# Feed-forward stage of a two-layer decoder: inner tensors laid out block by block, 16-bit integers in place of GpSimd's rounding, ScalarE clears the next diagonal buffer

### What is the reference?

```python
def _L0_ffn_ref(x, w_gate, w_up, w_down):        # x is the layernorm of the residual, (32, 128, 128); I = 384
    def act_qdq(x):                              # one scale for the whole tensor
        qmax = 2.0 ** (ACT_BITS - 1) - 1.0       # ACT_BITS = 16
        scale = jnp.maximum(jnp.max(jnp.abs(x)) / qmax, 1e-12)
        return jnp.clip(jnp.round(x / scale), -qmax - 1.0, qmax) * scale
    def fixed_qdq_u16(x):
        scale = 1.0 / 65536.0
        return jnp.clip(jnp.round(x / scale), 0.0, 65535.0) * scale
    x = act_qdq(x)
    up = act_qdq(x @ lpbq_dequant(w_up).T)
    gate = act_qdq(x @ lpbq_dequant(w_gate).T)
    sig = fixed_qdq_u16(jax.nn.sigmoid(gate))
    gate = act_qdq(gate * sig)
    o = act_qdq(gate * up)
    return o @ lpbq_dequant(w_down).T
...
x = x + _L0_attn_ref(_layernorm(x), ...)             # ALiBi causal attention, 16 heads of 8
x = x + _L0_xattn_ref(ctx_1024, _layernorm(x), ...)  # cross attention, 16 heads of 64
x = x + _L0_ffn_ref(_layernorm(x), ...)              # the part that is changed
x = x + _L1_attn_ref(_layernorm(x), ...)             # windowed attention
x = x + _L1_xattn_ref(_layernorm(x), ctx_1024, ...)
x = x + _L1_ffn_ref(_layernorm(x), ...)              # 64 experts, 6 of them per token
```

### What does the change do?

`up` and `gate` are stored block after block, so that a block is one run of 1536 numbers, and a maximum gives one column in place of three. The rounded `gate`, sigmoid and `up` are kept as int16 or uint16 tiles, written with a conversion by ScalarE (`g16`, `up16`) and VectorE (`u16`). GpSimd keeps only the five maxima over partitions. The scaling of `gate` by its step moves into the sigmoid's scale and the later scales. The maximum and the scale of `gate` are made before those of `up`; input rounding is subtracted when ScalarE evicts the transpose. The projection down fills a whole bank with a block, and x is updated in one instruction per block. `k_diag1` is cleared in eight parts by ScalarE in pass 4. The loops are unrolled. Nothing outside the feed-forward and the clearing is changed.

```diff
-def over_blocks(engine, body):
-    body(0, 0)
-    body(1, 1)
-    with engine.Fori(1, QN // 2 - 1) as i:
-        body(2 * i, 0)
-        body(2 * i + 1, 1)
-    body(QN - 2, 0)
-    body(QN - 1, 1)
+BW = FT * QW
 def block(t, n):
-    view = t[:].rearrange("p (n k) -> p n k", n=FT)
-    return view[:, :, n * QW:(n + 1) * QW] if isinstance(n, int) else view[:, :, bass.ds(n * QW, QW)]
-def half(t, u):
-    return t[:, u, :].rearrange("p (n k) -> p n k", n=FT)
+    return t[:, n * BW:(n + 1) * BW]
...
     def round_inputs(g):
+        rows = m.rq[:, g % 2, :]
+        wait(dve, s.transposed, g - 1)
         for q in range(GB):
             b = GB * g + q
-            last = nc.vector.tensor_scalar(m.xw[:, q * C:(q + 1) * C], tok(m.x, b), one(m.rstd, b),
-                                           one(m.shift, b), ALU.mult, ALU.add)
+            last = nc.vector.tensor_scalar(rows[:, q * C:(q + 1) * C], tok(m.x, b), one(m.rstd, b), one(m.shift, b),
+                                           ALU.mult, ALU.add)
         last.then_inc(s.normed, 1)
         dve.wait_ge(s.normed, g + 1)
-        nc.vector.tensor_scalar(m.rq[:], m.xw[:], col(IX), MAGIC, ALU.mult, ALU.add).then_inc(s.input_sums, 1)
-        dve.wait_ge(s.input_sums, g + 1)
-        wait(dve, s.transposed, g)
-        nc.vector.tensor_scalar(m.rq2[:], m.rq[:], MAGIC, None, ALU.subtract).then_inc(s.rounded, 1)
-        dve.wait_ge(s.rounded, g + 1)
-    def group_max(g):
-        dve.wait_ge(s.copied, 2 * FT * (g + 1))
-        for t, src in ((0, m.up), (1, m.gate)):
-            at = t * 32 + FT * g
-            dst = m.amax[:, at:at + FT] if isinstance(g, int) else m.amax[:, bass.ds(at, FT)]
-            last = nc.vector.tensor_reduce(dst, block(src, g), AX.X, ALU.max, apply_absolute_value=True)
-        last.then_inc(s.reduced, 1)
+        nc.vector.tensor_scalar(rows, rows, col(IX), MAGIC, ALU.mult, ALU.add).then_inc(s.input_sums, 1)
+    def group_max(g, t):
+        dve.wait_ge(s.copied, 2 * FT * g + FT * (t + 1))
+        nc.vector.tensor_reduce(m.amax[:, G * t + g:G * t + g + 1], block((m.up, m.gate)[t], g), AX.X, ALU.max,
+                                apply_absolute_value=True).then_inc(s.reduced, 1)
     round_inputs(0)
     round_inputs(1)
-    with dve.Fori(0, G - 2) as g:
-        round_inputs(g + 2)
-        group_max(g)
-    group_max(G - 2)
-    group_max(G - 1)
-    dve.wait_ge(s.reduced, G)
-    scale_of(global_max(m.amax[:, 32:32 + FT * G], 1), col(SX), SG)
-    scale_of(global_max(m.amax[:, 0:FT * G], 2), col(SX), SU)
+    for g in range(G):
+        group_max(g, 0)
+        if g + 2 < G:
+            round_inputs(g + 2)
+        group_max(g, 1)
+    dve.wait_ge(s.reduced, 2 * G)
+    scale_of(global_max(m.amax[:, G:2 * G], 1), col(SX), SG)
     nc.vector.memset(m.tmp[:, 7:8], 0.0).then_inc(s.scaled, 1)
-    def gates(n, u):
+    scale_of(global_max(m.amax[:, 0:G], 2), col(SX), SU)
+    nc.vector.tensor_scalar(m.tmp[:, 5:6], col(SG), 1.0 / 65536.0, None, ALU.mult).then_inc(s.scaled, 1)
+    def round_sigmoid(n):
+        dve.wait_ge(s.sigmoids, n + 1)
+        nc.vector.tensor_scalar(m.u16[:, n % 2, :], m.sig[:, n % 2, :], 65536.0, None, ALU.mult)\
+            .then_inc(s.rounded_sigmoids, 1)
+    def gated(n):
+        dve.wait_ge(s.rounded_sigmoids, n + 1)
+        nc.vector.tensor_tensor(block(m.gate, n), m.g16[:, n % 3, :], m.u16[:, n % 2, :], ALU.mult).then_inc(s.products, 1)
+    def product_max(n):
+        dve.wait_ge(s.products, n + 1)
+        nc.vector.tensor_reduce(m.amax[:, 2 * G + n:2 * G + n + 1], block(m.gate, n % G), AX.X, ALU.max,
+                                apply_absolute_value=True).then_inc(s.reduced, 1)
+    for n in range(G):
+        round_sigmoid(n)
+        if n > 0:
+            product_max(n - 1)
+        gated(n)
+    product_max(G - 1)
+    dve.wait_ge(s.reduced, 3 * G)
+    scale_of(global_max(m.amax[:, 2 * G:3 * G], 3), m.tmp[:, 5:6], S2)
+    nc.vector.tensor_scalar(m.tmp[:, 4:5], col(S2), col(SU), None, ALU.mult).then_inc(s.scaled, 1)
+    def hidden(n):
         dve.wait_ge(s.sums, n + 1)
-        nc.vector.tensor_scalar(block(m.gate, n), block(m.gate, n), MAGIC, col(SG), ALU.subtract, ALU.mult)\
-            .then_inc(s.gates, 1)
-    def gated(n, u):
-        dve.wait_ge(s.sigmoid_sums, n + 1)
-        nc.vector.tensor_scalar(half(m.sig, u), half(m.sig, u), MAGIC, 65535.0, ALU.subtract, ALU.min)\
-            .then_inc(s.rounded_sigmoids, 1)
-        dve.wait_ge(s.rounded_sigmoids, n + 1)
-        nc.vector.scalar_tensor_tensor(block(m.gate, n), half(m.sig, u), 1.0 / 65536.0, block(m.gate, n),
-                                       ALU.mult, ALU.mult).then_inc(s.products, 1)
-    def product_max(n, before):
-        dve.wait_ge(s.products, n + before + 1)
-        at = 64 + FT * n
-        dst = m.amax[:, at:at + FT] if isinstance(n, int) else m.amax[:, bass.ds(at, FT)]
-        nc.vector.tensor_reduce(dst, block(m.gate, n), AX.X, ALU.max, apply_absolute_value=True)\
-            .then_inc(s.reduced, 1)
-    def gate_body(n, u):
-        if not isinstance(n, int) or n + 1 < QN:
-            gates(n + 1, 1 - u)
-        gated(n, u)
-        product_max(n, 0)
-    gates(0, 0)
-    over_blocks(dve, gate_body)
-    dve.wait_ge(s.reduced, G + QN)
-    scale_of(global_max(m.amax[:, 64:64 + FT * QN], 3), 1.0, S2)
-    nc.vector.tensor_scalar(col(SO), col(S2), col(SU), None, ALU.mult).then_inc(s.scaled, 1)
-    def hidden_body(n, u):
-        dve.wait_ge(s.sums, QN + n + 1)
         dve.wait_ge(s.ups, n + 1)
-        nc.vector.scalar_tensor_tensor(block(m.gate, n), block(m.gate, n), MAGIC, block(m.up, n),
+        nc.vector.scalar_tensor_tensor(block(m.gate, n), block(m.gate, n), MAGIC, block(m.up16, n),
                                        ALU.subtract, ALU.mult).then_inc(s.products, 1)
-        product_max(n, QN)
-    over_blocks(dve, hidden_body)
-    dve.wait_ge(s.reduced, G + 2 * QN)
-    top = global_max(m.amax[:, 64:64 + FT * QN], 4)
-    link(nc.vector.tensor_copy(m.tmp[:, 4:5], col(SO)))
-    scale_of(top, m.tmp[:, 4:5], SO)
+    for n in range(G):
+        hidden(n)
+        if n > 0:
+            product_max(G + n - 1)
+    product_max(2 * G - 1)
+    dve.wait_ge(s.reduced, 4 * G)
+    dve.wait_ge(s.scaled, 3)
+    scale_of(global_max(m.amax[:, 3 * G:4 * G], 4), m.tmp[:, 4:5], SO)
     nc.vector.memset(m.tmp[:, 7:8], 0.0).then_inc(s.scaled, 1)
-    def round_hidden(n, u):
-        dve.wait_ge(s.sums, 2 * QN + n + 1)
-        wait(dve, s.hidden_out, GB * (n - 1))
-        nc.vector.tensor_scalar(half(m.sig, u), block(m.gate, n), MAGIC, None, ALU.subtract)\
-            .then_inc(s.hidden, 1)
-    def statistics(b):
-        nc.vector.bn_stats(m.stats[:, b, :] if isinstance(b, int) else
-                           m.stats[:, bass.ds(b, 1), :].rearrange("p a k -> p (a k)"), tok(m.x, b))\
-            .then_inc(s.measured, 1)
-    def down_body(n, u):
-        if not isinstance(n, int) or n + 1 < QN:
-            round_hidden(n + 1, 1 - u)
-        for q in range(GB):
-            dve.wait_ge(s.hidden_out, GB * n + q + 1)
-            x = tok(m.x, GB * n + q)
-            nc.vector.scalar_tensor_tensor(x, m.bank[q % 4][:, 0:128], col(SO), x, ALU.mult, ALU.add)\
-                .then_inc(s.updated, 1)
-        for q in range(GB):
-            dve.wait_ge(s.updated, GB * n + q + 1)
-            statistics(GB * n + q)
-    round_hidden(0, 0)
-    over_blocks(dve, down_body)
+    def round_hidden(n):
+        dve.wait_ge(s.sums, G + n + 1)
+        wait(dve, s.hidden_out, n - 1)
+        nc.vector.tensor_scalar(m.sig[:, n % 2, :], block(m.gate, n), MAGIC, None, ALU.subtract).then_inc(s.hidden, 1)
...
+    def update(n):
+        dve.wait_ge(s.hidden_out, n + 1)
+        x = block_x(m, n)
+        nc.vector.scalar_tensor_tensor(x, m.bank[n % 4][:], col(SO), x, ALU.mult, ALU.add).then_inc(s.updated, 1)
+    def statistics(n):
+        dve.wait_ge(s.updated, n + 1)
+        for b in range(GB * n, GB * n + GB):
+            nc.vector.bn_stats(m.stats[:, b, :], tok(m.x, b)).then_inc(s.measured, 1)
...
-    def copy_inputs(g, u):
+    col = lambda k: m.scal[:, k:k + 1]
+    def copy_inputs(g):
         act.wait_ge(s.transposed, g + 1)
         wait(act, s.projected, 2 * FT * (g - 1))
-        nc.scalar.copy(m.rqt[:, u, :], m.bank[6][:]).then_inc(s.rounded_t, 1)
-    def copies(g, u):
+        nc.scalar.activation(m.rqt[:, g % 2, :], m.bank[6][:], ACT.Identity, bias=m.magic[:, 1:2]).then_inc(s.rounded_t, 1)
+    def copies(g):
         for t in range(2 * FT):
             act.wait_ge(s.projected, 2 * FT * g + t + 1)
-            dst = m.up if t < FT else m.gate
-            at = (t % FT) * B * T + g * 512
-            nc.scalar.copy(dst[:, at:at + 512] if isinstance(g, int) else dst[:, bass.ds(at, 512)], m.bank[t][:])\
-                .then_inc(s.copied, 1)
-            if t == 2 and (not isinstance(g, int) or g + 1 < G):
-                copy_inputs(g + 1, 1 - u)
-    def rounding_sum(dst, src, scale, done):
```

(178 more changed lines are left out.)

### What does the profiler show before the change?

One profiled execution on the slowest core, in us unless ns is written; L12 is line 12 of the kernel. 1 busy time (PEld: TensorE's weight loads), 2 busy tenths in 40 slices (PEclk: granted clock), 3 DMA queues, 4 the chain that ended last, 5 costly groups with the idle time before them and its releaser, 6 DMA issues.

```text
span 2336.1 us, 47669 instructions
## 1 busy us (share of the span) xinstructions
PE 2050.2 (88%) x14977; PEld 1731.0 (74%) x14977; DVE 1684.1 (72%) x3711; ACT 1305.6 (56%) x3035; POOL 922.0 (39%) x981
## 2 busy tenths in 40 slices
PE   5999899999999999980068999888869999999998
PEld 3787689999999999830056888666647777777776
DVE  5666568888888887778865666666557777787775
ACT  2555456666666666655323555655535555555554
POOL 3111134444444444205322111233325666566665
PEclk8999999999999999995578999988769999999999
DMA  5444500000000000000014334444513333333333
GB/s 179 138 128 134 122 12 1 2 1 1 2 2 2 2 1 2 1 1 0 0 32 122 118 121 130 130 141 146 146 53 119 120 121 121 118 125 120 120 120 104
DMA packets 214035, 178.55 MB, mean 76 GB/s; under 512 B 36004, under 2 KB 180452, under 8 KB 213476
## 3 DMA queue, kind: packets, MB, share of 16 engines
q1 hardware_dynamic: 212988, 175.88, 25.0%
q10 hardware_dynamic: 864, 0.43, 0.1%
HBM read 133.77 MB, written 43.15 MB: 76 GB/s over the span
## 4 chain that ended last, share of the span: by engine, by line
PE 61%; issue 10%; SPq 8%; DVE 7%; POOL 7%; DMA 3%; ACT 2%; POOLq 0%; DVEq 0%; ACTq 0%
PE bank L784 7%; POOL h_lo L1909 6%; PE bank L748 5%; PE bank L750 5%; PE bank L749 5%; PE bank L1628 4%; PE bank L229 4%; PE bank L795 4%; PE bank L1629 4%; PE bank L1630 4%; SPq L632 4%; PE bank L240 3%; SPq L608 2%; PE bank L211 2%; PE bank L227 2%
## 5 line engine op out<-in xcount | busy, mean ns | idle before, releaser
L1909 POOL TENSOR_TENSOR h_lo<-h,h_hi 128x512 fp32r<-128x512 f32 x264 | 340.9, 1291 | 245.2 <-ACT h_hi L1729 244.7
L437 DVE TENSOR_REDUCE nm<-bank 128x4 f32<-128x512 f32 (+1 forms) x384 | 237.9, 620 | 237.7 <-PE bank L211 235.1
L1149 POOL TENSOR_TENSOR pw<-ew,rw 128x410 f32<-128x410 f32 x256 | 225.7, 882 | 368.6 <-DVE rw L1008 356.8
L359 ACT ACTIVATE pt<-bank 128x512 f32<-128x512 f32 (+1 forms) x384 | 228.3, 597 | 210.5 <-PE bank L229 207.0
L229 PE MATMUL bank<-q_pack,k_diag 128*128 128x128 f32 (+1 forms) x1536 | 267.2, 300 | 33.2 <-DMA q_pack<-nmt 33.2
L1850 DVE TENSOR_TENSOR bank<-bank,sl 128x512 f32<-128x512 f32 x264 | 184.1, 697 | 151.5 <-PE bank L1630 125.1
L904 ACT ACTIVATE ew<-bank,nmax 128x205 f32<-128x205 f32 x512 | 217.0, 432 | 133.8 <-DVE nmax L1000 133.8
L1722 ACT ACTIVATE sl<-bank 128x512 f32<-128x512 f32 x264 | 157.9, 598 | 238.7 <-PE bank L1630 236.1
L229 PEld LDWEIGHTS bank<-q_pack,k_diag 128*128 128x128 f32 (+1 forms) x1536 | 215.1, 188 | 65.0 <-issue 26.9
L784 PE MATMUL bank<-kvt,qs 128*128 128x205 f32 x1024 | 221.7, 339 | 0.0
L1628 PE MATMUL bank<-x_hi,w_hi 128*128 128x512 f32 x528 | 210.1, 398 | 0.0
(11 more groups left out here) (320 smaller groups left out, 5422.8 us busy)
## 6 DMA issues: line engine op xcount, KB each, us to landing
share_b<-share_rows SPq DMA_DIRECT2D x256, 256.0 KB, 3.2
q_pack<-q_rows SPq DMA_DIRECT2D x96, 256.0 KB, 3.1
k_diag<-k_rows SPq DMA_DIRECT2D x256, 64.0 KB, 2.7
q_rows<-q_hi SPq DMA_DIRECT2D x96, 128.0 KB, 2.1
k_rows<-k_hi SPq DMA_DIRECT2D x96, 128.0 KB, 2.1
raw<-in_experts SPq DMA_DIRECT2D x33, 192.0 KB, 2.5
q_rows<-q_lo SPq DMA_DIRECT2D x48, 128.0 KB, 2.1
k_rows<-k_lo SPq DMA_DIRECT2D x48, 128.0 KB, 2.1
```

Source lines behind the costliest of these rows:

```text
L359: nc.scalar.activation(m.pt[0:a.keys, c, :, :].rearrange("p h t -> p (h t)"), m.flip[c % 2][0:a.keys, :], ACT.Exp).then_inc(s.exped.semaph ...
L437: nc.vector.tensor_reduce(m.nm[:, u % 2, :].rearrange("p (h c) -> p c h", c=NC)[:, c, :], m.score[c % 2][:, 0:HC * a.columns].rearrange("p ...
L1149: nc.gpsimd.tensor_tensor(m.pw[:, k, :, 0:KW], m.ew[:, k, :, :], m.rw[:, k, :].unsqueeze(2).broadcast_to([128, 2, KW]), ALU.mult)\
L1909: nc.gpsimd.tensor_tensor(m.h_lo[:, k % 3, :], m.h[:, (k + u) % 2, :], m.h_hi[:, k % 3, :].bitcast(F32), ALU.subtract).then_inc(s.los, 1)
```

### How long did it take before?

| | |
|---|---|
| time, median of 3 runs | 2345.48 us |
| the profiled execution's own time | 2337.89 us |
| its span | 2336.1 us |
| busy PE / VectorE (DVE) / ScalarE (ACT) / GpSimd (POOL) | 2050.2 / 1684.1 / 1305.6 / 922.0 us |
| feed-forward, first projection to the last maximum of pass 1 | 1000.05 to 1050.2 us |
| pass 2 (sigmoid, product), first ScalarE work to the partition maximum | 1053.43 to 1122.66 us |
| pass 3 (product with `up`) | 1124.40 to 1162.72 us |
| pass 4 (rounding, projection down, update), to the last statistics | 1164.64 to 1198.78 us |
| start of the first normalisation of the next attention | 1207.99 us |

### What did the forecast say?

VectorE was taken to set the time, busy 62.5 of 69 us in pass 2. Savings of 29, 7, 3, 3 and 5 us on one chain sum to 47 us, 41 with slow conversion: 2300 us, range 2289 to 2312.

### Faster or slower?

The edit saved 2.4% of the run time.

The changed kernel takes 2289.95 us (median of 4 runs, 2283.11 to 2293.63), beside 2347.19 us (median of 4, 2338.67 to 2350.82) for the kernel before. The ratio is 0.9758, with a 95% interval of 0.9722 to 0.9794. The profiled execution has a span of 2281.3 us, 54.8 us less than before's 2336.1 us.

What follows compares the result with a forecast made beforehand.

Steps and rivals of the forecast that it cites:

- Pass 2: Second feed-forward pass: three VectorE instructions per block in place of four, products undisturbed by GpSimd; 40 for 69 us, 29 saved.
- The conversion to uint16: VectorE's step replacing the subtraction: about 0.95 us; if 16-bit writes cost its speed, 1.75 us and 23 us saved there.
- The forecast way to a slower kernel: VectorE handles mixed 16-bit and float operands at about 4.6 us in 24 instructions: about 2370 us; slower by over 0.5%, chance 0.02.
- Pass 3: Third feed-forward pass: two 1.76 us instructions per block and a delayed start, about 31 in place of 38 us, 7 saved.
- The delay by ScalarE's roundings: Start of the third pass: held up by ScalarE's four roundings of `up`, counted within its about 31 us.
- Pass 4: Fourth feed-forward pass: rounding falls from 1.73 towards 0.95 us, four updates become one, TensorE bounds at 3 us per block; 3 saved.
- The clear: Behind the fourth pass: the 6.92 us clear leaves GpSimd's path, with the 5.48 us statistics step beside it; 5 us saved.
- Pass 1: First feed-forward pass: one maximum and one scale less before ScalarE may begin; 3 us saved.

### Why was the prediction right, and where its sizes were off?

**The main cause.** GpSimd's rounding of `up` was slowing VectorE, which bounds passes 2 and 3. With that rounding left out of the old kernel and nothing else touched, pass 2 fell from 69.2 to 51.2 us and pass 3 from 38.3 to 29.9 us: 26.4 of the 53.3 us that the changed stage saves. With GpSimd's rounding put back into the changed kernel the two passes rose by 20.3 us and the time from 2289.95 to 2308.39 us, in sets of runs between which the kernel before itself moved by 11 us. VectorE wasn't waiting for rounded values: none of its instructions in pass 2 reads `up`. In the same traces the product of 128x1536 numbers takes 1.75 us with GpSimd idle and 4.6 us beside its subtraction. The Trainium skill (SBUF — State Buffer, "Who interferes with whom") says that a VectorE instruction in a two-port mode contends with GpSimd, that one with two SBUF inputs contends with a GpSimd instruction that reads SBUF, and that a `tensor_reduce` never does on this chip. These traces agree: products (two inputs, 1.75 us) and conversions (one input, 0.95 us) are held up until GpSimd is nearly or quite done, maxima of 1.74 us are not.

**Pass 2, 29 us forecast, 28.8 us measured.** Right as a sum. 18.0 us of it came with GpSimd's rounding alone. The other 10.8 us were forecast as one VectorE instruction less per block, of four. By the timelines that instruction is worth some 7.1 us, since two of the eight ran while VectorE waited anyway; 1.7 us is a ScalarE step less ahead of the first block, and some 2 us is closer packing of the starts. That the terms met the total is partly luck: the start was put at 5 us and took 6.0 us, the eight blocks at 35 us and took 34.4 us. The conversion to uint16 was assumed at 0.95 us, with 1.75 us as the risk; it took 0.95 us. The forecast way to a slower kernel, mixed 16-bit operands at 4.6 us, did not occur: the product of int16 and uint16 took 1.75 us.

**Pass 3, 7 us forecast, 8.5 us measured.** The mechanism was right, the size short by 1.5 us. The forecast added durations of 1.76 us; the instructions follow one another every 1.67 us, and fifteen times 0.09 us is nearly all of that error. The delay by ScalarE's roundings was there: VectorE waited 1.3 us for it before its second product. Of the 8.5 us, 8.4 us came with GpSimd's rounding alone.

**Pass 4, 3 us forecast, 6.5 us measured.** This was the largest mis-sized term, for two reasons. First, it was forecast that TensorE would bound a block at 3 us, which took the time of a group of 24 matmuls, with the end of the last one modelled, for their spacing. TensorE did bound it, but at 2.68 us, which over eight blocks is some 2.6 us less. The group in the old trace:

```profile
1176.84 2.94 PE L1535 MATMUL bank<-wdn_t,sig 128*128 128x128 f32 x24 [0.32 <-DVE x L1435]
```

Second, some 1.2 of the 6.5 us is TensorE's clock, which the forecast left out. In the second 3 us of the projection the profiled execution of the old kernel was granted 0.56 of full speed, near the lower of its two levels, and that of the changed kernel 0.99, the upper. The old kernel without GpSimd's rounding was granted 1.00 there, and its pass 4, otherwise the same, took 32.7 us in place of 34.2 us, with 1.2 us of the difference there when the first block of x was updated. What made the clock rise sooner is open: TensorE had stood still for 122, 81 and 96 us in these three, and for 81 us in the changed kernel with the old layout, which was granted 0.60. The windows of the old kernel and of the old kernel without the rounding:

```profile
1171.20:1174.20 3.00, 3.00 (x17) 3.00 (x17) 1.14 (x4) 3.00 (x3) 0.00 (x0) 0.56 0.00 0
```

```profile
1146.50:1149.50 3.00, 3.00 (x29) 3.00 (x28) 2.31 (x8) 3.00 (x3) 0.00 (x0) 1.00 0.00 0
```

A block took 3.5 to 3.7 us before (1174.79 to 1178.38 in the old timeline is 3.59), 3.09 us in the changed kernel with the old strided layout, and 2.68 us in the changed kernel. So of the gain per block about 0.4 us is the layout, through the rounding that takes 0.95 in place of 1.74 us; over the whole pass that is 2.9 us. About 0.5 us per block is what else changed there, of which 0.4 us is one update of x of 0.75 us in place of four that took 1.11 us together. The layout did nothing in passes 2 and 3. The Trainium skill (VectorE: DVE Perf Modes, "What auto-detection actually checks") has the two-port mode, the faster one, for a single source when it and the destination lie in SBUF and their outermost dimensions are both even or equal. This case agrees: from a block of three runs into one run of 1536 numbers it took 1.74 us, from one run into one run 0.95 us.

**The clear, 5 us forecast, 5.8 us measured.** Right. With the clear back on GpSimd the stretch to the attention was 9.1 us in place of 3.4 us, and pass 4 stayed at 27.6 us: ScalarE had room. The cause was not the clear's own 6.92 us, but the statistics step that waited 5.4 us for it.

**Pass 1, 3 us forecast, 3.4 us measured.** Right; the end of it is one maximum and one scale shorter. Between its last copy and its first step of pass 2 ScalarE stood still for 6.69 us in the old kernel and 3.48 us in the changed one, 3.2 of the 3.4 us. The scale of `gate` came first in the old kernel too; what is new is that ScalarE starts as soon as it is there. The first line is of the old kernel, the second of the changed one:

```profile
1053.43 3.23 ACT L1465 ACTIVATE gate<-gate,magic,scal 128x1536 f32<-128x1536 f32 x2 [6.69 <-DVE tmp L1367]
```

```profile
1052.62 3.04 ACT L1448 ACTIVATE g<-gate,scal 128x1536 int16<-128x1536 f32 x2 [3.48 <-DVE tmp L1348]
```

**The whole.** The sum was 47 us and the stage saved 53.3 us: 3.5 us from pass 4, 1.5 us from pass 3, and the rest in three terms under 1 us. The medians differ by 57.2 us, and the interval of the ratio holds 53 us. That put the measured 2289.95 us at the lower edge of the predicted range of 2289 to 2312 us, whose middle was 10 us too high. That the median fell 1 us inside the range and not outside it is luck: one of its four runs took 2283.11 us, and the kernel before moved by 11 us from one set of runs to the next. The same data also shows what a median can't: the layout (2.9 us) and the clear (5.7 us) lie below the 10 us between executions, and single runs with the one or the other undone took 2287.0 and 2289.4 us; their size is read from the trace alone.

### What carries over to other kernels?

If an instruction's longest duration is over twice its median while the shape is the same, look at what the other engines do at that moment before counting instructions: here half of the gain was an engine that worked "for free" beside the bound one. Work handed to GpSimd is cheap only beside VectorE instructions that it does not hold up, here the maxima, and dear beside products of two SBUF tensors and fast one-source passes; an idle ScalarE was the better place, for the rounding and for the clear. When passes are added up, use the spacing of starts, not the durations, for both VectorE and TensorE. Before two traces are compared stage by stage, compare the granted clock of the stage: here it made some 1.2 us of a gain of 6.5 us.

### What did the runs show of the hardware that was not expected?

GpSimd's two float32 steps differ. The summary of its lines, in the changed kernel with GpSimd's rounding (ns: least, median, most):

```profile
L1547 POOL TENSOR_SCALAR up<-up,scal x8: 1531/2857/2958, 1056.0 to 1124.0; 128x1536 f32<-128x1536 f32 x8
L1550 POOL TENSOR_SCALAR up<-up x8: 4082/4083/5485, 1058.9 to 1126.2; 128x1536 f32<-128x1536 f32 x8
```

The multiply and add took 1.53 us at its least, beside a maximum; the subtraction never took less than 4.08 us, beside a product each time. Whether it takes so long by itself was not tried. A product that began 0.2 us after it took 4.65 us, more than the 4.08 us and less than 4.08 and 1.75 us together, so about 1 us of the product's own time overlaps the wait.

A `memset` on GpSimd, which reads nothing, held up a step of VectorE over 128x32 numbers for 5.4 us (0.18 us without it) when that step had one source, and not one with two (0.21 us). The Trainium skill has the second half of this too (SBUF — State Buffer, "Who interferes with whom"): two SBUF inputs collide with a GpSimd instruction that reads SBUF, not with one that only writes.

A strided block worked on in place, three runs of 512 into the same three runs, took 1.28 us (the old subtraction and scaling of `gate`), between the 0.95 us of one run into one run and the 1.74 us of three runs into one. It also reads a scalar from SBUF, which the other two don't; over 512 numbers in one run that made 0.06 us (0.49 against 0.43 us), so most of the difference is the layout. The conversion from float32 to uint16 cost VectorE nothing: 0.95 us, as float32 to float32.
